# Who negates the imaginary operand: the projection through memory, or ScalarE chunk by chunk

## The chip, the cores and the metric

The kernel runs on one core of a Trainium2 chip. A core has five engines that run their own instruction streams and meet only at semaphores: TensorE (PE, matmuls; PEld is its weight load), VectorE (DVE), ScalarE (ACT), GpSimd (POOL) and SyncE (SP). SyncE does nothing here but issue transfers; ScalarE issues some too, between its computations, on a queue of its own. The metric is the device time of one execution in microseconds.

## The reference

A recommender tower: embeddings and a 1024x2048 input go through two encoders (a real and an imaginary part), attention over four states, an output projection, an interference stage, a measurement, and a small top network. The two parts that matter here:

```
attn_r = out_r @ Wo_r.T + bo_r
attn_i = out_i @ Wo_i.T + bo_i
R = einsum('bnd,ned->bne', attn_r, int_Wr) - einsum('bnd,ned->bne', attn_i, int_Wi)
I = einsum('bnd,ned->bne', attn_r, int_Wi) + einsum('bnd,ned->bne', attn_i, int_Wr)
...
f = cos(phase) * strength[..., None]
sup_r = einsum('bijd,bjd->bd', f, R)
sup_i = einsum('bijd,bjd->bd', f, I)
```

The minus in R is made by multiplying with a negated copy of `attn_i`, so that both products add up in one PSUM bank. Each number is carried as two parts, a rounded high part and the low rest, and each product is three matmuls (high by high, low by high, high by low).

## The kernel before

Two phases follow each other, with a barrier between them.

**The projection** (`output_projection_phase`, from L897). The 1024 rows with 4 states are 8 tiles of 512 columns. A tile has two components (c = 0 real, c = 1 imaginary), each with four feature blocks of 128. For each component TensorE fills four PSUM banks (48 matmuls). ScalarE reads a bank with the bias as the high part (`attn_hi`, L1040), VectorE makes the low part (`attn_lo`, L991), and ScalarE stores two blocks at a time, a pair, to memory (`attn_scratch`, L1031), the high part and then the low part. `attn` has one place for each block, so a component waits until the stores of the last have landed (`attn_stored`). VectorE's queue goes: low parts of a component, then the split of the next tile's operand for that component (L984, L986). Besides, the phase prepares three quarters of the interference weights in halves, one for each of tiles 1 to 6: SyncE loads a half into `wo_stage` (L948), ScalarE rounds it after its tile's last store (L1052), GpSimd subtracts (L966), and only then may SyncE load the next half. In SyncE's queue the next half stands ahead of the operand loads of a following tile (L939).

**The interference stage** (`interference_phase`, from L1060). Its 8 tiles have 8 chunks each (a state and a half of the features). SyncE loads a chunk of `a` into one of three places (L1133) when TensorE has used the one before in that place (`chunk_used`). ScalarE writes the negated imaginary part into the third slot of the same place (L1211), TensorE then does 24 matmuls (L1197). ScalarE copies the finished banks out (L1225); VectorE works on units of half a tile (`superpose`, from L1346) and ends each with a write of `sup` (L1385). SyncE stores `sup` of a tile two tiles behind the chunk loads, in the same queue (L1153), and VectorE waits for that store before it overwrites `sup` (L1384). ScalarE's negations stand at fixed places between its other work on a unit (L1289 to L1310): after `zero_states` and after `begin_f`, which both wait for VectorE, after the copies of banks, and after `first_guess`.

The lines of the loop that the prediction follows, beside the program below:

```
sp.wait_ge(int_split, j)                                        # L947, ahead of L948
act.wait_ge(attn_stored[et // 2], 32 * (2 * tile + c))          # L1038, ahead of every second read of a bank
pool.wait_ge(int_rounded, j + 1)                                # L965
```

Of the kernel before, what the change touches and what calls it, by code (L numbers as in the profile page):

```python
# [7 lines left out]
F32 = mybir.dt.float32  # L8
# [6 lines left out]
P = 128  # L15
# [881 lines left out]
def output_projection_phase(nc, t, scr, int_w):  # L897
    with ExitStack() as ctx:
# [7 lines left out]
        o_stage = sb("o_stage", [P, 2, DK, NB])  # L906
        o = [sb("o_hi", [P, 2, DK, NB], F32R), sb("o_lo", [P, 2, DK, NB], F32R)]
        attn = [sb("attn_hi", [P, DK, NB], F32R), sb("attn_lo", [P, DK, NB], F32R)]
        stage = sb("wo_stage", [P, MATRIX])
        wo_bias = sb("wo_bias", [P, 2, DK])  # L910
        banks = ctx.enter_context(nc.psum_tensor("wo_banks", [P, 2 * DK, NB], F32))
# [11 lines left out]
        hi_out = sem("attn_hi_out")  # L923
        lo_out = sem("attn_lo_out")
        attn_stored = [sem(f"attn_stored{pair}") for pair in range(2)]

        block = ctx.enter_context(nc.Block())
        FILLS = 2 * DK
# [94 lines left out]
        @block.scalar  # L1023
        def _(act):
            act.wait_ge(bias_loaded, 16)

            def store(tile, c, pair):
                ks = slice(2 * pair, 2 * pair + 2)
                act.wait_ge(lo_out, FILLS * tile + DK * c + 2 * pair + 2)
                for part in range(2):  # L1030
                    act.dma_start(scr["attn"][tile, pair, c, part].rearrange("k p x -> p k x"),  # L1031
                                  attn[part][:, ks, :].bitcast(F32)).then_inc(attn_stored[pair], 16)

            def project(tile, c):
                for et in range(DK):
                    x = DK * c + et
                    if et % 2 == 0 and 2 * tile + c:
                        act.wait_ge(attn_stored[et // 2], 32 * (2 * tile + c))  # L1038
                    act.wait_ge(bank_full, FILLS * tile + x + 1)
                    act.activation(attn[0][:, et, :], banks[:, x, :], ACT.Identity,  # L1040
                                   bias=wo_bias[:, c, et:et + 1]).then_inc(hi_out, 1)
                    if et == 2:
                        store(tile, c, 0)
                store(tile, c, 1)

            for tile in range(ROW_TILES):
                for c in range(2):
                    project(tile, c)
                if 1 <= tile <= INT_HALVES:
                    j = tile - 1  # L1050
                    act.wait_ge(stage_loaded, 16 * (2 + j + 1))
                    act.activation(int_w.half(0, j // 2, j % 2), stage[:], ACT.Copy).then_inc(int_rounded, 1)  # L1052
            for pair in range(2):
                act.wait_ge(attn_stored[pair], 32 * 2 * ROW_TILES)


PAIRS = ((0, 1), (0, 2), (0, 3), (1, 2), (1, 3), (2, 3))
# [2 lines left out]
def interference_phase(nc, t, scr, strength, int_w, meas):  # L1060
    with ExitStack() as ctx:  # L1061
# [30 lines left out]
        banks = ctx.enter_context(nc.psum_tensor("ri_banks", [P, N, 2, D], F32))  # L1092

        a_loaded = [sem(f"a_loaded{j}") for j in range(A_PLACES)]
        a_negated = sem("a_negated")
        chunk_used = sem("chunk_used")
        last_loaded = sem("int_last_loaded")
        last_rounded = sem("int_last_rounded")
# [28 lines left out]
        @block.sync  # L1127
        def _(sp):
            def load_a(i):
                tile, n, kh = i // CHUNKS, i % CHUNKS // 2, i % 2  # L1130
                if i >= A_PLACES:
                    sp.wait_ge(chunk_used, i - A_PLACES + 1)
                sp.dma_start(a[:, i % A_PLACES, 0:2, :, :, :].rearrange("p c w k b -> p (c w) k b").bitcast(F32),  # L1133
                             scr["attn"][tile, kh, :, :, :, :, n * P:(n + 1) * P]
                             .rearrange("c w k p b -> p (c w) k b")).then_inc(a_loaded[i % A_PLACES], 16)

            def load_last(kh):
                if kh:
                    sp.wait_ge(last_split, kh)
                sp.dma_start(last_stage, t["int_w"][N - 1, :, kh * MATRIX:(kh + 1) * MATRIX]) \  # L1140
                    .then_inc(last_loaded, 16)

            for i in range(A_PLACES):
                load_a(i)
            load_last(0)
            load_a(A_PLACES)
            load_last(1)
            for i in range(A_PLACES + 1, CHUNKS * ROW_TILES):
                load_a(i)
                if i % CHUNKS == CHUNKS - 1 and i // CHUNKS >= 2:  # L1150
                    tile = i // CHUNKS - 2
                    sp.wait_ge(sup_done, 2 * (tile + 1))
                    sp.dma_start(scr["sup"][tile].rearrange("c p e -> p c e"), sup[:]).then_inc(sup_stored, 16)  # L1153
            for tile in range(ROW_TILES - 2, ROW_TILES):
                if tile == ROW_TILES - 1:
                    for m, name in enumerate(("w_Mr", "w_Mi")):
                        sp.wait_ge(ri_read, UNITS - 2 + m)
                        sp.dma_start(m_stage[m], t[name]).then_inc(m_loaded[m], 16)
                sp.wait_ge(sup_done, 2 * (tile + 1))
                sp.dma_start(scr["sup"][tile].rearrange("c p e -> p c e"), sup[:]).then_inc(sup_stored, 16)  # L1160
            sp.wait_ge(sup_stored, 16 * ROW_TILES)
# [18 lines left out]
        def _(pe):  # L1180
            TERMS = (((REAL, 0), (NEG_IMAG, 1)), ((REAL, 1), (IMAG, 0)))

            def products(tile, n):
                if tile:
                    pe.wait_ge(ri_out, 4 * (tile - 1) + 2 * (n // 2) + 2)
                for kh in range(2):
                    if tile == 0 and n == N - 1:
                        pe.wait_ge(last_split, kh + 1)
                    pe.wait_ge(a_negated, CHUNKS * tile + 2 * n + kh + 1)
                    place = (CHUNKS * tile + 2 * n + kh) % A_PLACES  # L1190
                    for c in range(2):
                        for k in range(KH):
                            for v, m in TERMS[c]:
                                for ap, wp in PARTS:
                                    at_first = kh == 0 and k == 0 and v == REAL and (ap, wp) == PARTS[0]
                                    at_last = kh == 1 and k == KH - 1 and v != REAL and (ap, wp) == PARTS[-1]
                                    last = pe.matmul(banks[:, n, c, :], a[:, place, v, ap, k, :],  # L1197
                                                     int_w.state[n][:, wp, KH * kh + k, m, :],
                                                     start=at_first, stop=at_last)
                    last.then_inc(chunk_used, 1)  # L1200
# [4 lines left out]

        @block.scalar
        def _(act):
            def negate(i):
                place = i % A_PLACES
                act.wait_ge(a_loaded[place], 16 * (i // A_PLACES + 1))  # L1210
                act.activation(a[:, place, NEG_IMAG, :, :, :].rearrange("p w k b -> p (w k b)"),  # L1211
                               a[:, place, IMAG, :, :, :].rearrange("p w k b -> p (w k b)").bitcast(F32),
                               ACT.Copy, scale=-1.0).then_inc(a_negated, 1)

            def round_last(kh):
                act.wait_ge(last_loaded, 16 * (kh + 1))
                act.activation(int_w.half(0, N - 1, kh), last_stage, ACT.Copy).then_inc(last_rounded, 1)
# [43 lines left out]
                               ACT.Copy, scale=scale).then_inc(m_rounded, 1)  # L1261

            act.wait_ge(consts_set, 5)
            for i in range(3):
                negate(i)
            act.activation(s_scaled[:].rearrange("p t i j -> p (t i j)"),
                           strength[:].rearrange("p t i j -> p (t i j)"), ACT.Copy, scale=1.0 / COS_SCALE) \
                .then_inc(s_done, 1)
            act.wait_ge(s_done, 1)
            round_last(0)  # L1270
            negate(3)
            round_last(1)
            negate(4)
            negate(5)
            read(0, 0, 0)
            read(0, 0, 1)
            for i in range(6, 9):
                negate(i)
            read(0, 1, 0)
            read(0, 1, 1)  # L1280
            squares(0)
            negate(9)
            first_guess(0)
            negate(10)
            chunk = 11
            for u in range(UNITS):
                tile, half = u // 2, u % 2
                more = tile + 1 < ROW_TILES
                zero_states(u)  # L1289
                if chunk < CHUNKS * ROW_TILES:  # L1290
                    negate(chunk)
                    chunk += 1
                if half == 0:
                    squares(u + 1)
                begin_f(u)
                if chunk < CHUNKS * ROW_TILES:
                    negate(chunk)
                    chunk += 1
                if half == 1 and more:
                    read(tile + 1, 1, 0)  # L1300
                    read(tile + 1, 1, 1)
                    squares(u + 1)
                if chunk < CHUNKS * ROW_TILES:
                    negate(chunk)
                    chunk += 1
                if u + 1 < UNITS:
                    first_guess(u + 1)
                if chunk < CHUNKS * ROW_TILES:
                    negate(chunk)
                    chunk += 1  # L1310
                if half == 0 and more:
                    read(tile + 1, 0, 0)
                    read(tile + 1, 0, 1)
# [533 lines left out]
def build(nc, t, out):  # L1847
    scr = {"u": nc.dram_tensor("u_scratch", [ALL_TILES, P, B], F32, kind="Internal").ap(),
           "h": nc.dram_tensor("h_scratch", [2 * ENC_TILES, P, B], F32, kind="Internal").ap()}
    scr["o"] = nc.dram_tensor("o_scratch", [ROW_TILES, HEADS, P, NB], F32, kind="Internal").ap()  # L1850
    scr["attn"] = nc.dram_tensor("attn_scratch", [ROW_TILES, 2, 2, 2, KH, P, NB], F32, kind="Internal").ap()
    scr["sup"] = nc.dram_tensor("sup_scratch", [ROW_TILES, 2, P, D], F32, kind="Internal").ap()
    encoders_phase(nc, t, scr)
    with nc.sbuf_tensor("strength", [P, ROW_TILES, N, N], F32) as strength:
# [69 lines left out]
```

## Time and profile before

| | us |
|---|---|
| median of three runs | 3182.31 (3182.02 to 3186.43) |
| the profiled execution's own time | 3182.75 |
| its span | 3180.9 |
| projection, first matmul to the next stage's first load | 2297.5 to 2512.5 |
| interference stage, first load to the end of its last unit | 2512.5 to about 2965 |

Busy over the whole span: TensorE 2949.1 us (93%), VectorE 1269.1 (40%), ScalarE 915.1 (29%), GpSimd 896.9 (28%). Most of TensorE's work is in the encoders and the attention, ahead of 2297; the two stages here are 21% of the span. The page's chain of what ended last only reaches back into the top network (5% of the span), so what limits these two stages is read from waits and from the order of time.

### The profile page before, as it was taken

How to read it: one execution, taken by the hardware profiler on the slowest of the kernel's cores; microseconds unless marked ns; L12 is line 12 of the kernel's file. 1: busy time of each engine (PE TensorE's matmuls, PEld its weight loads, DVE VectorE, ACT ScalarE, POOL GpSimd, SP SyncE). 2: the span in 40 equal slices, each digit the busy share in tenths (PEclk: the TensorE clock that was granted, in tenths of full speed). 3: DMA queues.
4: the chain of work that ended last, by engine and by line, in shares of the span. 5: the costliest groups of instructions: out<-in, count | busy, mean ns of one | idle time of the engine just before them, and what ended most of it. 6: DMA issues, size and time to landing. Idle time of an engine off the chain costs nothing. (4 is left out here: it accounts for less than half of the span.)

```text
span 3180.9 us, 34455 instructions
## 1 busy us (share of the span) xinstructions
PE 2949.1 (93%) x13136; PEld 2426.6 (76%) x13136; DVE 1269.1 (40%) x1217; ACT 915.1 (29%) x1175; POOL 896.9 (28%) x609
## 2 busy tenths in 40 slices
PE   8999999999999999999699999999798899995397
PEld 6888877888888888888588888888676677774375
DVE  4323455533323030000333433333354268989525
ACT  2000011100222020000455555555322244444323
POOL 5555555754554545443500000000011200000000
PEclk9999999999999999999899999999899999998698
DMA  5221234422544252221411001110377633232201
GB/s 179 75 74 69 73 114 163 139 73 69 189 159 166 94 175 73 76 74 48 141 53 53 31 27 48 53 53 26 92 266 263 218 90 99 85 98 66 80 21 34
DMA packets 212066, 316.20 MB, mean 99 GB/s; under 512 B 14881, under 2 KB 113185, under 8 KB 209570
## 3 DMA queue, kind: packets, MB, share of 16 engines
q1 hardware_dynamic: 179170, 229.27, 23.1%
q10 hardware_dynamic: 31808, 85.99, 7.0%
q8 instruction: 43, 0.70, 0.1%
q0 software_dynamic: 1024, 0.07, 0.0%
q14 instruction: 21, 0.17, 0.0%
HBM read 208.32 MB, written 106.96 MB: 99 GB/s over the span
## 5 line engine op out<-in xcount | busy, mean ns | idle before, releaser
L217 PE MATMUL ps<-mov_hi,w_hi 128*128 128x512 f32 x2176 | 674.3, 391 | 21.1 <-DVE mov_lo L351 13.7
L217 PE MATMUL ps<-mov_lo,w_hi 128*128 128x512 f32 x2176 | 671.1, 390 | 0.0
L217 PE MATMUL ps<-mov_hi,w_lo 128*128 128x512 f32 x2176 | 671.0, 390 | 0.0
L193 POOL TENSOR_TENSOR w_hi<-w_stage,zeros 128x512 fp32r<-128x512 f32 x272 | 379.8, 1396 | 668.7 <-PE ps L217 505.4
L217 PEld LDWEIGHTS ps<-mov_hi,w_hi 128*128 128x128 f32 x2176 | 408.5, 188 | 110.9 <-issue 13.5
L217 PEld LDWEIGHTS ps<-mov_lo,w_hi 128*128 128x128 f32 x2176 | 409.2, 188 | 85.3
L217 PEld LDWEIGHTS ps<-mov_hi,w_lo 128*128 128x128 f32 x2176 | 409.0, 188 | 85.3
L196 POOL TENSOR_TENSOR w_lo<-w_stage,w_hi 128x512 fp32r<-128x512 f32 x272 | 425.7, 1565 | 21.3
L1197 PE MATMUL ri_banks<-int,a 128*128 128x512 f32 x1536 | 369.8, 403 | 37.8 <-ACT a L1211 37.8
L267 ACT ACTIVATE out_sb<-ps,bias_cols 128x1024 f32<-128x1024 f32 x68 | 76.0, 1117 | 1084.5 <-PE ps L217 1080.9
L1197 PEld LDWEIGHTS ri_banks<-int,a 128*128 128x128 f32 x1536 | 294.4, 193 | 113.2 <-ACT a L1211 24.2
L966 POOL TENSOR_TENSOR int<-wo_stage,int 128x2048 fp32r<-128x2048 f32 x6 | 29.6, 4941 | 894.3 <-ACT int L1052 894.3
L795 DVE TENSOR_TENSOR masked<-ps_x,same_row 128x1024 f32<-128x1024 f32 x64 | 78.4, 1224 | 336.6 <-PE ps_x L635 336.6
L365 DVE TENSOR_TENSOR dev<-out_sb,shift 128x1024 f32<-128x1024 f32 x30 | 41.5, 1384 | 398.9 <-ACT out_sb L267 398.9
L713 ACT ACTIVATE k_both<-banks,qk_bias 64x512 f32<-64x512 f32 x256 | 174.8, 683 | 72.5 <-PE banks L608 69.8
L781 DVE CAST sr_hi<-sr_stage 128x512 fp32r<-128x512 f32 x32 | 11.4, 420 | 341.4 <-DMA sr_stage<-u_scratch 341.4
L351 DVE TENSOR_TENSOR mov_lo<-load_sb,mov_hi 128x1024 fp32r<-128x1024 f32 x48 | 75.6, 1604 | 170.0 <-ACT mov_hi L302 169.5
L1017 PE MATMUL wo_banks<-o_hi,wo_hi 128*128 128x512 f32 x256 | 105.0, 410 | 39.8 <-DVE o_lo L986 39.8
L608 PE MATMUL banks<-sr_hi,qkv_hi 128*128 128x512 f32 x256 | 105.4, 412 | 27.1 <-DVE qkv_lo L770 21.1
L1545 POOL MEMSET top_averager<- 128x128 f32 x1 | 0.2, 204 | 434.4 <-POOLq L1061 434.4
L635 PE MATMUL ps_x<-k_both,q_cat 128*128 128x256 f32 x512 | 120.8, 378 | 0.0
L635 PEld LDWEIGHTS ps_x<-k_both,q_cat 128*128 128x128 f32 x512 | 96.8, 189 | 15.1
(205 smaller groups left out, 3980.9 us busy)
## 6 DMA issues: line engine op xcount, KB each, us to landing
w_stage<-in_w_enc SPq DMA_DIRECT2D x272, 256.0 KB, 3.0
u_scratch<-out_sb ACTq DMA_DIRECT2D x68, 512.0 KB, 2.6
a<-attn_scratch SPq DMA_DIRECT2D x64, 512.0 KB, 3.9
load_sb<-u_scratch SPq DMA_DIRECT2D x32, 512.0 KB, 5.2
h_scratch<-load_sb ACTq DMA_DIRECT2D x32, 512.0 KB, 4.9
load_sb<-h_scratch SPq DMA_DIRECT2D x32, 512.0 KB, 4.7
o_scratch<-o_sb SPq DMA_DIRECT2D x64, 256.0 KB, 2.0
o_stage<-o_scratch SPq DMA_DIRECT2D x32, 512.0 KB, 10.3
```

Of the source, the lines that this page charges most:

```text
L193: pool.tensor_tensor(w[0][:, q, :], w_stage[:, q, :], zeros[:], ALU.add) \
L196: pool.tensor_tensor(w[1][:, q, :], w_stage[:, q, :], w[0][:, q, :].bitcast(F32), ALU.subtract).then_inc(w_split, 1)
L217: last = pe.matmul(ps[:, j, half * HALF:(half + 1) * HALF], w[wp][:, q, kk * P:(kk + 1) * P], mov[mp][:, k, half * HALF:(half + 1) * HALF] ...
L267: act.activation(out_sb[:, j, :], ps[:, j, :], ACT.Identity, bias=bias[:, bass.ds(tile, 1)]).then_inc(tile_out, 1)
L351: dve.tensor_tensor(mov[1][:, k, :], load_sb[:, k % PLACES, :], mov[0][:, k, :].bitcast(F32), ALU.subtract) \
L365: dve.tensor_tensor(dev[:], out_sb[:, j, :], shift[:], ALU.subtract).then_inc(centred, 1)
L608: last = pe.matmul(banks[:, x % BANKS, :], lhs, rhs, start=n == 0, stop=n == len(products) - 1)
L635: last = pe.matmul(ps_scores[:, g // 2, (g % 2) * 2 * P:(g % 2 + 1) * 2 * P], q_cat[:, et % 2, a, g, :], k_both[:, et % 2, a, :, g, :], st ...
L713: return act.activation(dst.rearrange("p g x -> p (g x)"), banks[src, (4 * et + m) % BANKS, :], ACT.Identity, scale=scale, bias=qk_bias[sr ...
L795: dve.tensor_tensor(masked[:].rearrange("p g m b -> p (g m) b"), ps_scores.rearrange("p k (x b) -> p (k x) b", b=GR), same_row[:].unsqueez ...
L1017: last = pe.matmul(banks[:, DK * c + et, :], wts[wp][:, c, k, et * P:(et + 1) * P], o[op][:, c, k, :], start=k == 0 and (wp, op) == PARTS[ ...
L1197: last = pe.matmul(banks[:, n, c, :], a[:, place, v, ap, k, :], int_w.state[n][:, wp, KH * kh + k, m, :], start=at_first, stop=at_last)
```

## The change

The projection gets two buffers, `neg_hi` and `neg_lo`, one block each. After the ordinary stores of a pair of the imaginary component, ScalarE takes its two blocks one after the other: it waits until the last negated stores have landed, negates both parts, and stores them to a third component of `attn_scratch`. The interference stage loads three components of a chunk and not two, TensorE waits for that load, and the 64 negations go from ScalarE's queue there. The phase ends when the negated stores have landed, too.

```diff
+        neg = [sb("neg_hi", [P, NB], F32R), sb("neg_lo", [P, NB], F32R)]
...
+                if c:
+                    for kk in range(KH):
+                        x = 4 * tile + 2 * pair + kk
+                        if x:
+                            act.wait_ge(neg_stored, 32 * x)
+                        for part in range(2):
+                            act.activation(neg[part][:], attn[part][:, 2 * pair + kk, :].bitcast(F32), ACT.Copy,
+                                           scale=-1.0).then_inc(negated, 1)
+                        for part in range(2):
+                            act.wait_ge(negated, 2 * x + part + 1)
+                            act.dma_start(scr["attn"][tile, pair, 2, part, kk], neg[part][:].bitcast(F32)) \
+                                .then_inc(neg_stored, 16)
...
+            act.wait_ge(neg_stored, 32 * 4 * ROW_TILES)
...
-                sp.dma_start(a[:, i % A_PLACES, 0:2, :, :, :].rearrange("p c w k b -> p (c w) k b").bitcast(F32),
+                sp.dma_start(a[:, i % A_PLACES, :, :, :, :].rearrange("p c w k b -> p (c w) k b").bitcast(F32),
...
-                    pe.wait_ge(a_negated, CHUNKS * tile + 2 * n + kh + 1)
-                    place = (CHUNKS * tile + 2 * n + kh) % A_PLACES
+                    i = CHUNKS * tile + 2 * n + kh
+                    place = i % A_PLACES
+                    pe.wait_ge(a_loaded[place], 16 * (i // A_PLACES + 1))
...
-            def negate(i):
-                place = i % A_PLACES
-                act.wait_ge(a_loaded[place], 16 * (i // A_PLACES + 1))
-                act.activation(a[:, place, NEG_IMAG, :, :, :].rearrange("p w k b -> p (w k b)"),
-                               a[:, place, IMAG, :, :, :].rearrange("p w k b -> p (w k b)").bitcast(F32),
-                               ACT.Copy, scale=-1.0).then_inc(a_negated, 1)
...
-    scr["attn"] = nc.dram_tensor("attn_scratch", [ROW_TILES, 2, 2, 2, KH, P, NB], F32, kind="Internal").ap()
+    scr["attn"] = nc.dram_tensor("attn_scratch", [ROW_TILES, 2, 3, 2, KH, P, NB], F32, kind="Internal").ap()
```

All calls of `negate` in the interference stage go as well.

ScalarE in the projection, the imaginary component of tile 1 and the rounding behind it, before (`attn_hi` and `attn_lo` are the two parts, `wo_stage` the weight half):

```order
L1040 ACTIVATE attn_hi<-wo_banks,wo_bias 128x512 [waits wo_bank_full,attn_stored0]
L1040 ACTIVATE attn_hi<-wo_banks,wo_bias 128x512 [waits wo_bank_full]
L1040 ACTIVATE attn_hi<-wo_banks,wo_bias 128x512 [waits wo_bank_full,attn_stored1]
L1031 DMA attn_scratch<-attn_hi 128x2x512 [waits attn_lo_out]
L1031 DMA attn_scratch<-attn_lo 128x2x512
L1040 ACTIVATE attn_hi<-wo_banks,wo_bias 128x512 [waits wo_bank_full]
L1031 DMA attn_scratch<-attn_hi 128x2x512 [waits attn_lo_out]
L1031 DMA attn_scratch<-attn_lo 128x2x512
L1052 ACTIVATE int<-wo_stage 128x2048 [waits wo_stage_loaded]
```

The same place now, from the first pair's stores to the second pair's (`neg_stored` is the landing of the last negated block):

```order
L1034 DMA attn_scratch<-attn_hi 128x2x512 [waits attn_lo_out]
L1034 DMA attn_scratch<-attn_lo 128x2x512
L1042 ACTIVATE neg_hi<-attn_hi 128x512 [waits neg_stored]
L1042 ACTIVATE neg_lo<-attn_lo 128x512
L1046 DMA attn_scratch<-neg_hi 128x512 [waits attn_negated]
L1046 DMA attn_scratch<-neg_lo 128x512 [waits attn_negated]
L1042 ACTIVATE neg_hi<-attn_hi 128x512 [waits neg_stored]
L1042 ACTIVATE neg_lo<-attn_lo 128x512
L1046 DMA attn_scratch<-neg_hi 128x512 [waits attn_negated]
L1046 DMA attn_scratch<-neg_lo 128x512 [waits attn_negated]
L1055 ACTIVATE attn_hi<-wo_banks,wo_bias 128x512 [waits wo_bank_full]
L1034 DMA attn_scratch<-attn_hi 128x2x512 [waits attn_lo_out]
```

Eight instructions have come between the first pair's stores and the read of the fourth bank, and the same eight stand behind the second pair's stores, ahead of the rounding.

ScalarE in the interference stage, one tile's worth of it (two units), before (`a<-a` is the negation, `ri<-ri_banks` the copy of banks):

```order
L1244 ACTIVATE mag<-ri_squares,zero_at 128x1024 [waits unit_done]
L1211 ACTIVATE a<-a 128x512 [waits a_loaded1]
L1252 ACTIVATE unit<-prod,strength,s_scaled 128x256 [waits first_cos]
L1252 ACTIVATE unit<-prod,strength,s_scaled 128x256 x3
L1211 ACTIVATE a<-a 128x512 [waits a_loaded2]
L1225 ACTIVATE ri<-ri_banks 128x1024 [waits ri_read,chunk_used] x2
L1233 ACTIVATE ri_squares<-ri 128x2048 [waits inverse_done,zero_done,ri_out]
L1211 ACTIVATE a<-a 128x512 [waits a_loaded0]
L1237 ACTIVATE ri_squares<-mag,tiny 128x1024 [waits mag2_done]
L1240 ACTIVATE ri_squares<-ri_squares 128x1024 [waits root_done]
L1211 ACTIVATE a<-a 128x512 [waits a_loaded1]
```

The same unit now:

```order
L1253 ACTIVATE mag<-ri_squares,zero_at 128x1024 [waits unit_done]
L1261 ACTIVATE unit<-prod,strength,s_scaled 128x256 [waits first_cos]
L1261 ACTIVATE unit<-prod,strength,s_scaled 128x256 x3
L1234 ACTIVATE ri<-ri_banks 128x1024 [waits ri_read,chunk_used] x2
L1242 ACTIVATE ri_squares<-ri 128x2048 [waits inverse_done,zero_done,ri_out]
L1246 ACTIVATE ri_squares<-mag,tiny 128x1024 [waits mag2_done]
L1249 ACTIVATE ri_squares<-ri_squares 128x1024 [waits root_done]
```

The four negations of a unit are gone and the rest keeps its order; the waits on `a_loaded` that they carried now stand on TensorE's first matmul of each chunk.

## Rows read from the trace of the kernel before

**Rows 1.** Windows: length, busy us (count) of each engine, granted clock, DMA share, GB/s

```profile
2297.50:2512.50 215.00, 186.92 (x768) 151.58 (x768) 101.23 (x96) 54.24 (x70) 29.66 (x7) 0.93 0.78 259
...
2640.20:2894.10 253.90, 231.60 (x962) 184.03 (x961) 223.61 (x242) 111.48 (x140) 0.00 (x0) 0.97 0.31 94
```

**Rows 2.** Waits in the projection, ScalarE's and SyncE's: total us, times, longest

```profile
ACT attn_hi L1040 <- PE wo_banks L1017: 74.3, 31, 22.5
ACT attn_hi L1040 <- DMA attn_scratch<-attn_lo: 69.5, 14, 10.7
...
SPq L948 <- POOL int L966: 116.5, 5, 23.8
```

**Rows 3.** SyncE in order of time, the first and fifth weight load that wait for GpSimd

```profile
2356.34 0.33 SPq L948 DMA_DIRECT2D wo_stage<-in_int_w  x1
...
2467.02 0.33 SPq L948 DMA_DIRECT2D wo_stage<-in_int_w  x1
```

**Rows 4.** One period in order of time: start, duration, engine, line, idle before and releaser

```profile
2410.61 0.33 SPq L948 DMA_DIRECT2D wo_stage<-in_int_w  x1
...
2423.82 1.23 DVE L984 CAST o_hi<-o_stage 128x2048 fp32r<-128x2048 f32 x1 [10.86 <-DMA o_stage<-o_scratch]
...
2428.73 0.37 ACTq L1031 DMA_DIRECT2D attn_scratch<-attn_hi  x1
2429.13 0.49 ACTq L1031 DMA_DIRECT2D attn_scratch<-attn_lo  x1
2429.66 0.69 ACT L1040 ACTIVATE attn_hi<-wo_banks,wo_bias 128x512 fp32r<-128x512 f32 x1 [3.62 <-DVE attn_lo L991]
2431.16 0.37 ACTq L1031 DMA_DIRECT2D attn_scratch<-attn_hi  x1
...
2432.13 1.92 ACT L1052 ACTIVATE int<-wo_stage 128x2048 fp32r<-128x2048 f32 x1 [1.78 <-DVE attn_lo L991]
...
2434.13 4.93 POOL L966 TENSOR_TENSOR int<-wo_stage,int 128x2048 fp32r<-128x2048 f32 x1 [23.55 <-ACT int L1052]
```

**Rows 5.** Prices: two negations; landings alone; late in the projection; within 2410:2420

```profile
2734.51 1.14 ACT L1211 ACTIVATE a<-a 128x512 fp32r<-128x512 f32 x2
...
o_scratch<-o_sb SPq DMA_DIRECT2D x64, 256.0 KB, 2.0
...
attn_scratch<-attn_hi ACTq DMA_DIRECT2D x4, 512.0 KB, 2.8
attn_scratch<-attn_lo ACTq DMA_DIRECT2D x4, 512.0 KB, 3.9
...
attn_scratch<-attn_lo ACTq DMA_DIRECT2D x1, 512.0 KB, 11.9
```

**Rows 6.** The projection's two ends: stores of tiles 0 and 6, first rounding, end

```profile
2326.87 0.37 ACTq L1031 DMA_DIRECT2D attn_scratch<-attn_hi  x1
...
2349.36 1.92 ACT L1052 ACTIVATE int<-wo_stage 128x2048 fp32r<-128x2048 f32 x1 [1.78 <-DVE attn_lo L991]
...
2483.93 0.37 ACTq L1031 DMA_DIRECT2D attn_scratch<-attn_hi  x1
...
2512.49 2.00 SPq L1133 DMA_DIRECT2D a<-attn_scratch  x3
```

**Rows 7.** Interference stage: the wait in total, one tile in time, the chunk loads

```profile
DVE sup L1385 <- DMA sup_scratch<-sup: 26.0, 6, 4.6
...
2711.77 40.82 PE L1197 MATMUL ri_banks<-int,a 128*128 128x512 f32 x168 [2.59 <-ACT a L1211]
...
2720.37 1.23 DVE L1337 TENSOR_TENSOR ri_squares<-ri_squares,mag 128x1024 f32<-128x1024 f32 x1 [0.46 <-ACT ri_squares L1240]
...
2741.98 0.58 SPq L1153 DMA_DIRECT2D sup_scratch<-sup  x1
...
2747.25 0.69 DVE L1385 TENSOR_TENSOR sup<-prod 128x512 f32<-128x512 f32 x1 [4.57 <-DMA sup_scratch<-sup]
...
a<-attn_scratch SPq DMA_DIRECT2D x64, 512.0 KB, 3.9
```

More of the change, by code:

```diff
@@ L925, in output_projection_phase @@
         attn_stored = [sem(f"attn_stored{pair}") for pair in range(2)]
+        negated = sem("attn_negated")
+        neg_stored = sem("neg_stored")
         block = ctx.enter_context(nc.Block())
@@ L1094, in interference_phase @@
         a_loaded = [sem(f"a_loaded{j}") for j in range(A_PLACES)]
-        a_negated = sem("a_negated")
         chunk_used = sem("chunk_used")
@@ L1263, in _ @@
             act.wait_ge(consts_set, 5)
-            for i in range(3):
-                negate(i)
             act.activation(s_scaled[:].rearrange("p t i j -> p (t i j)"),
@@ L1270, in _ @@
             round_last(0)
-            negate(3)
             round_last(1)
-            negate(4)
-            negate(5)
             read(0, 0, 0)
             read(0, 0, 1)
-            for i in range(6, 9):
-                negate(i)
             read(0, 1, 0)
@@ L1281, in _ @@
             squares(0)
-            negate(9)
             first_guess(0)
-            negate(10)
-            chunk = 11
             for u in range(UNITS):
@@ L1289, in _ @@
                 zero_states(u)
-                if chunk < CHUNKS * ROW_TILES:
-                    negate(chunk)
-                    chunk += 1
                 if half == 0:
@@ L1295, in _ @@
                 begin_f(u)
-                if chunk < CHUNKS * ROW_TILES:
-                    negate(chunk)
-                    chunk += 1
                 if half == 1 and more:
@@ L1302, in _ @@
                     squares(u + 1)
-                if chunk < CHUNKS * ROW_TILES:
-                    negate(chunk)
-                    chunk += 1
                 if u + 1 < UNITS:
                     first_guess(u + 1)
-                if chunk < CHUNKS * ROW_TILES:
-                    negate(chunk)
-                    chunk += 1
                 if half == 0 and more:
```

## The prediction

> **What bounds the kernel now.** I read the windows by stage first, then the waits of the projection, then SyncE's queue, then one tile of the projection in order of time, and last the interference stage. The reader is to see two stages with different limits.
>
> The projection takes 215 us from its first matmul to the next stage's first load [rows 1]. TensorE is busy for 186.92 us of it, but no engine is the limit: a loop through four of them is. SyncE waits 116.5 us in five waits for GpSimd's subtraction [rows 2], because the load of the next half of the interference weights stands in its queue ahead of the next tile's operand loads. Those five loads leave between 2356.34 and 2467.02, that is four periods of 27.7 us [rows 3]. Inside a period [rows 4]: SyncE issues at 2410.61; VectorE gets the operand at 2423.82 and splits it before it touches the second component's low parts; so ScalarE's store of that component's first pair is issued only at 2428.73, s for short. ScalarE then needs 3.4 us to its rounding of the weights at 2432.13, which takes 1.92 us, GpSimd follows at 2434.13 for 4.93 us, and at 2439.06 SyncE may issue again. Everything ScalarE does between s and its rounding lengthens the period one for one.
>
> The interference stage runs five tiles in 253.9 us, 50.8 us each, with VectorE busy 223.61 us [rows 1]. VectorE stands still in it for one thing: six waits of 26.0 us in all for the store of `sup` [rows 7], which SyncE issues late (2741.98, landing for VectorE at 2747.25) because it stands behind a chunk load that waits for TensorE. TensorE in turn is late since it waits for negations that ScalarE keeps behind its own waits for VectorE, 2.59 us before the 168 matmuls at 2711.77 [rows 7].
>
> **What the change does in the interference stage.** 64 negations leave ScalarE's queue and TensorE waits for the load itself. Without the negation waits TensorE needs at most its seven chunks in 40.82 us plus one more, 40.82 x 8/7 = 46.7 us a tile, a slow stretch of the clock included [rows 7]. VectorE needs 50.8 less 4.3 of waiting (26.0 over six), 46.5 us, and where the waits go a small one of 0.46 us for ScalarE comes back, as it stands in the units that do not wait for the store [rows 7]: 47.0. So the stage becomes VectorE's, by a narrow margin: 26.0 - 6 x 0.46 = **23 us gained**. Each chunk's load grows from 512 to 768 KB. It lands in 3.9 us now [rows 7]; 256 KB more, at the 1.5 us that separate two 512 KB landings (below), make 4.7. It is hidden by the two chunks ahead, 11.7 us of matmuls. If that cover were gone the 23 us would be too. At the stage's start the first load lands 0.8 us later and 0.6 us of negation goes: nothing. Bounds: 0, if TensorE stays late, to 28, if the small waits don't return. I take 23.
>
> **What it does in the projection.** For every tile, in the second component, ScalarE negates four features tile by tile, each as a high and a low part, and stores both, into one pair of buffers. So each reuse waits until the last pair has landed, and what stands behind the wait on ScalarE is the read of the fourth PSUM bank, the second pair's stores, the rounding and the whole next tile; GpSimd, SyncE, VectorE and TensorE wait behind these.
>
> Prices: two back-to-back 128x512 negations take 1.14 us; a 256 KB store of SyncE lands 2.0 us after its issue; in the unloaded part of the stage the high store lands after 2.8 us and the low one, issued 0.4 us later, after 3.9 us, so 1.5 us behind the first: they queue [rows 5]. Issuing a pair takes 0.9 us [rows 4]. The chain from s, after both ordinary stores are issued at s+0.9: negate to s+2.1; issue to s+3.0; these land behind the ordinary pair (s+4.3) and half as big, so at s+4.3+1.5 = s+5.8; second negation to s+6.95, issue to s+7.9; then the fourth bank's read, and its store 1.5 us later as now (2429.66 to 2431.16), at s+9.4. The second pair repeats it: landing at s+9.4+5.8 = 15.2, negation, issue, end at **s+17.4**, where s+3.4 stands now. That is 14.0 us a tile.
>
> Is s itself moved? It hangs on VectorE's wait for the operand load, which hangs on the burst, so it stays some 17 us behind SyncE's issue, and the negations lie wholly behind it, after the burst. The four periods grow from 27.7 to 41.7: 4 x 14.0 = 56 us. Ahead of the first: tile 0's store at 2326.87 [rows 6] plus 17.4 is 2344.3; tile 1's first component, now at ScalarE's own pace, and the landing of its two stores take 2.1+4.3 to the first read of the second component and 9.2 to its store (third read behind the second store's landing at 4.6+4.3), 2353.5; plus 17.4 is 2370.9, against 2349.36 now [rows 6]: 21.5 us. Behind the last: from tile 6's store at 2483.93 to the stage's end at 2512.49 are 28.6 us now [rows 6]; then 17.4 + 1.9 rounding + 9.2 + 17.4 and some 1.9 for the last landing, 47.8: 19.2 us. Together **97 us lost**. TensorE stays ahead of ScalarE in all of it: a component is 186.92/16 = 11.7 us of matmuls [rows 1], two of them in a period of 41.7.
>
> Bounds. Below: if nothing queues and a negated pair lands 2.0 us after its last issue (s+4.5 for s+5.8), 1.3 us go from two landings a tile, 21 us in eight tiles: 76. The bare work, four times 1.14+0.9 a tile, is 65 us in eight tiles; it can't be a gain, since ScalarE has no step less here. Above: under the burst the low store took 11.9 us for 3.9 [rows 5]; 8 us on one of the two landings of each tile is 64 more, 161. I take 97, from the unloaded row, since s lies behind the burst.
>
> One rule bears on the lower bound. For the row's 2.0 us of a 256 KB store the Trainium skill (DMA: Bandwidth & Descriptors, Anatomy of one DMA) has a fixed 2.0 us, mostly the confirmation from the target memory, plus bytes over 436 GB/s, fitted on another path than ScalarE's: 2.6 us. By it the lower bound's landing would be s+5.1 and the loss 87 and not 76; the row says 2.0, and the row decides.
>
> **Sum.** 97 - 23 = +74 us on the profiled execution's 3182.75: **3257 us**. The median of the runs is 3182.31, 0.4 us away; I leave that out.
>
> **The rivals.**
> - The negated stores do not queue behind the ordinary ones. For: two issues may overlap in 16 engines. Against: 2.8 and 3.9 [rows 5]. +76-23: 3236 us. 17%.
> - The queues load up: 17 MB more in the stage whose DMA share is 0.78 already [rows 1], and landings go toward the 11.9 us. Against: the stage also gets longer, and the store part of a tile lies behind the burst. Half the upper bound's excess, +32: 3289 us; all of it, 3321. 17%.
> - The interference stage gains nothing: bigger loads, and TensorE's 46.7 against VectorE's 47.0 leaves hardly any slack, so the `sup` store stays late. 3182.75+97 = 3280 us. 12%.
> - Not slower: ScalarE stood idle 161 us in the projection (74.3 of it for TensorE, 69.5 for stores, the rest for VectorE [rows 2]), and the negations fit into that. It decides if something other than ScalarE's end of tile sets SyncE's issue, at a period above 41.7 us. Then only the 23 us count: 3160 us. The 116.5 us of SyncE [rows 2] speak against it. 4%.
>
> **How the numbers follow.** The forecast itself has 50%, with 3240 to 3275 as its own range. To hold 8 in 10 the range takes in the first and third rivals and the nearer half of the second: 3222 to 3305. About 0.2%, 6.4 us, is what a measurement of this kernel can tell from no change; only the last rival lies below it. Faster 0.03, same 0.01, slower 0.96.
>
> **What would show it.** In the changed profile SyncE's weight loads should stand about 42 us apart, ScalarE should show two waits a tile for the negated stores, of 2 to 3 us each, and the stage should last some 312 us. VectorE's waits for the `sup` store should be gone and five tiles of the interference stage take about 235 us. The prediction is wrong if the weight loads keep under 35 us, or if the waits for the negated stores are near 10 us, or if VectorE still waits for that store.

## The result and the profile after

The changed kernel takes 3251.6 us (median of 4 runs, 3247.7 to 3253.1), the kernel before 3182.5 in the same comparison: a ratio of 1.0213, 95% interval 1.0195 to 1.023. The profiled execution took 3251.62, with a span of 3249.8. Slower, as forecast, by 69 us where 74 were predicted. By stretches of the two traces, cut at the same events:

| stretch | before | after | difference | predicted |
|---|---|---|---|---|
| start to the first weight load that waits for GpSimd | 2356.3 | 2373.6 | +17.3 | +21.5 |
| four periods, to the fifth such load | 110.7 | 157.2 | +46.6 | +56 |
| from there to the first chunk load | 45.5 | 63.9 | +18.4 | +19.2 |
| interference, to the last store of `sup` | 456.5 | 434.4 | -22.2 | -23 |
| last store of `sup` to the end (code unchanged) | 211.9 | 220.7 | +8.8 | 0 |

The two stages by windows, after (length, busy us and count of PE, PEld, DVE, ACT, POOL, granted clock, DMA share, GB/s), the second one from one store of `sup` to the fifth behind it, as in [rows 1]:

```profile
2296.00:2594.72 298.72, 193.00 (x768) 154.31 (x768) 100.30 (x96) 89.28 (x134) 27.75 (x6) 0.81 0.73 242
2718.54:2943.66 225.12, 222.89 (x962) 180.16 (x961) 213.34 (x225) 88.31 (x96) 0.00 (x0) 1.00 0.51 152
```

The projection has become 84 us longer with the same matmuls and fewer gigabytes a second (242, 259 before). ScalarE works 35 us more in it, for 64 negations. TensorE's granted clock is lower there (0.81 for 0.93), but ScalarE waits less for TensorE than before (next rows), so that isn't what the stage lost. In the interference stage TensorE now stands still for 2 us of 225, and its granted clock went from 0.97 to 1.00. These 225 us are five tiles of TensorE, 45.0 us each, which runs ahead of VectorE here: VectorE did 225 instructions in them, for 242 in the five tiles before. VectorE's own tile is read below.

The waits of the projection after, ScalarE's and SyncE's (total, times, longest), against [rows 2]:

```profile
ACT neg_hi L1042 <- DMA attn_scratch<-neg_lo: 71.9, 24, 5.3
ACT attn_hi L1055 <- DMA attn_scratch<-attn_lo: 70.3, 16, 10.0
...
ACT attn_hi L1055 <- PE wo_banks L1020: 34.3, 9, 22.4
...
SPq L951 <- POOL int L969: 177.4, 5, 36.2
```

ScalarE's new wait for its own negated stores is 71.9 us, and half of its idle time for TensorE went (74.3 to 34.3), since it is later now. (A third of the 24 waits, the 1.76 us ahead of a tile's third block, fall into time in which ScalarE waits for VectorE and issues the next ordinary stores anyway.) SyncE's wait for GpSimd grew by 61 us in five waits, 12.2 us each. SyncE's weight loads, against [rows 3], and the first chunk load:

```profile
2373.64 0.33 SPq L951 DMA_DIRECT2D wo_stage<-in_int_w  x1
...
2530.87 0.33 SPq L951 DMA_DIRECT2D wo_stage<-in_int_w  x1
2594.72 3.50 SPq L1148 DMA_DIRECT2D a<-attn_scratch  x3
```

Four periods of 39.3 us, for 27.7. One of them on ScalarE in order of time, from s (2430.32, the issue of the second component's first pair) to the rounding, against [rows 4]; start, duration, and in brackets the idle time before with what ended it:

```profile
2430.32 0.37 ACTq L1034 DMA_DIRECT2D attn_scratch<-attn_hi  x1
2430.72 0.50 ACTq L1034 DMA_DIRECT2D attn_scratch<-attn_lo  x1
2431.26 0.63 ACT L1042 ACTIVATE neg_hi<-attn_hi 128x512 fp32r<-128x512 f32 x1 [7.88 <-DVE attn_lo L994]
...
2432.45 1.00 ACTq L1046 DMA_DIRECT2D attn_scratch<-neg_lo  x1
2435.86 0.63 ACT L1042 ACTIVATE neg_hi<-attn_hi 128x512 fp32r<-128x512 f32 x1 [3.44 <-DMA attn_scratch<-neg_lo]
2436.40 0.61 ACT L1042 ACTIVATE neg_lo<-attn_lo 128x512 fp32r<-128x512 f32 x1
2436.52 0.33 ACTq L1046 DMA_DIRECT2D attn_scratch<-neg_hi  x1
2437.04 0.33 ACTq L1046 DMA_DIRECT2D attn_scratch<-neg_lo  x1
2437.41 0.69 ACT L1055 ACTIVATE attn_hi<-wo_banks,wo_bias 128x512 fp32r<-128x512 f32 x1 [0.40 <-ACT neg_lo L1042]
2438.92 0.38 ACTq L1034 DMA_DIRECT2D attn_scratch<-attn_hi  x1
...
2444.70 0.63 ACT L1042 ACTIVATE neg_hi<-attn_hi 128x512 fp32r<-128x512 f32 x1 [3.68 <-DMA attn_scratch<-neg_lo]
...
2446.26 1.92 ACT L1067 ACTIVATE int<-wo_stage 128x2048 fp32r<-128x2048 f32 x1 [0.40 <-ACT neg_lo L1042]
```

The rounding starts at s+15.9 (s+3.4 before, s+17.4 predicted). Within it there are two real waits, 3.44 and 3.68 us, for the store of the pair just negated.

In the interference stage VectorE's waits (total, times, longest) and the ends of two units, against [rows 7] (a unit is half a tile; the two orders of ScalarE shown for this stage under the change are one unit each):

```profile
DVE sup L1372 <- DMA sup_scratch<-sup: 1.9, 1, 1.9
```

```profile
2771.00 0.69 DVE L1372 TENSOR_TENSOR sup<-prod 128x512 f32<-128x512 f32 x1
2772.14 1.22 DVE L1324 TENSOR_TENSOR ri_squares<-ri_squares,mag 128x1024 f32<-128x1024 f32 x1 [0.45 <-ACT ri_squares L1249]
...
2794.49 0.69 DVE L1372 TENSOR_TENSOR sup<-prod 128x512 f32<-128x512 f32 x1
```

Of 26.0 us of waiting for the store 1.9 are left; a unit takes 23.5 us, so a tile 47.0, and the small wait of 0.45 stands in this unit as in most. Those are the numbers predicted. The stores of `sup`, which follow TensorE's pace through the chunk loads ahead of them, stand 44.5 us apart at first and 47.0 at the end of the window (2896.68 and 2943.66): TensorE can't run ahead any farther, and VectorE is the stage's limit now.

### The profile page after: what moved, and what is told of

Read it like the earlier page. It is cut to its first block and busy times, and to the rows that moved or that the text cites. A ratio compares the mean times of both kernels' runs of the same rounds, so it can differ in the third digit from the quotient of the medians.

```text
span 3249.8 us, 34518 instructions
## 1 busy us (share of the span) xinstructions
PE 2948.1 (91%) x13136; PEld 2427.1 (75%) x13136; DVE 1268.5 (39%) x1217; ACT 917.0 (28%) x1175; POOL 896.2 (28%) x609
## 5 line engine op out<-in xcount | busy, mean ns | idle before, releaser
L217 PE MATMUL ps<-mov_hi,w_hi 128*128 128x512 f32 x2176 | 674.8, 391 | 18.7 <-DVE mov_lo L351 12.2
L1213 PE MATMUL ri_banks<-int,a 128*128 128x512 f32 x1536 | 358.1, 395 | 28.7 <-DMA a<-attn_scratch 26.4
L1020 PEld LDWEIGHTS wo_banks<-o_hi,wo_hi 128*128 128x128 f32 x256 | 52.0, 203 | 117.9 <-DVE o_lo L989 88.7
```

The lines of the kernel that those rows point to most:

```text
L217: last = pe.matmul(ps[:, j, half * HALF:(half + 1) * HALF], w[wp][:, q, kk * P:(kk + 1) * P], mov[mp][:, k, half * HALF:(half + 1) * HALF] ...
L1020: last = pe.matmul(banks[:, DK * c + et, :], wts[wp][:, c, k, et * P:(et + 1) * P], o[op][:, c, k, :], start=k == 0 and (wp, op) == PARTS[ ...
```

## The experiments

Each ratio is to the kernel before on the same chip (medians there 3185 to 3187 us).

**1. The projection's part alone.** The changed projection, and in the interference stage two components a load and ScalarE's 64 negations, as before.

```diff
-   sp.dma_start(a[:, place, :, ...], scr["attn"][tile, kh, :, ...])       # three components
+   sp.dma_start(a[:, place, 0:2, ...], scr["attn"][tile, kh, 0:2, ...])   # and negate(i) on ScalarE
```

> The projection of the changed kernel (negates, stores a third component), the interference stage of the kernel before (loads two components, ScalarE negates). Theory A (ScalarE's chain is longer in the projection, and the gain of the interference stage is TensorE's freedom from ScalarE) and theory B (17 MB more traffic slow the projection) both expect the projection to take about 299 us as in the changed kernel, against 215, and the interference stage to show the six waits of 26 us for the sup store again: some 3265 us. If the projection were only 215 us, the loss of the changed kernel would sit elsewhere.

Measured: 3272.6 us, ratio 1.0263 (1.0246 to 1.028), which is 84 us. VectorE's waits in the interference stage (total, times, longest):

```profile
DVE sup L1401 <- DMA sup_scratch<-sup: 25.7, 6, 4.5
```

From the first of all weight loads to the first chunk load pass 287.6 us (2313.78 to 2601.34), 286.5 in the change and 202.8 in the kernel before. The loss is the projection's, and the `sup` waits are back as in [rows 7].

**2. The interference part alone.** The old projection; TensorE waits for two loads, and nothing is negated.

```diff
+   sp.dma_start(a[:, place, NEG_IMAG, ...], scr["attn"][tile, kh, IMAG, ...]).then_inc(a_loaded[place], 16)
-   pe.wait_ge(a_negated, CHUNKS * tile + 2 * n + kh + 1)
+   pe.wait_ge(a_loaded[place], 32 * (i // A_PLACES + 1))
```

> The projection of the kernel before; the interference stage of the changed kernel, but the third part of each chunk is loaded by a second transfer from the imaginary component, so its sign is not turned: the same bytes and waits, no negation anywhere. Theory A: TensorE no longer waits, the sup store goes out early, VectorE sets 47 us a tile: 22 us less than before, 3160 us. The rival (the larger loads take the gain back, or TensorE's stalls don't hold VectorE) expects 3175 to 3183 us.

Measured: 3164.8 us, ratio 0.9936 (0.992 to 0.9953), a gain of 20 us, with the waits gone:

```profile
DVE sup L1359 <- DMA sup_scratch<-sup: 1.8, 1, 1.8
```

The two halves, +2.63% and -0.64%, add up to +1.99%, and the whole change's +2.13% lies within their intervals: no third effect of the change is needed.

**3. Four pairs of buffers.** The change, but in tiles 0 to 4 the four features go to four places (borrowed from memory that is free in this phase), so that three of four waits go; the number of negations and stores stays.

```diff
-                        if x:
+                        if x and (tile > 4 or pair == kk == 0):
                             act.wait_ge(neg_stored, 32 * x)
...
-                            act.activation(neg[part][:], ...
+                            act.activation(neg_at(x, part), ...
```

> The changed kernel, with four pairs of buffers for the negated blocks in tiles 0 to 4 (they lie in interference weights that are not filled yet) and the single pair in tiles 5 to 7. Bytes, stores and negations are the same; in tiles 0 to 4 ScalarE no longer waits for a landing between blocks. Theory A: the stretch from the first ordinary store to the rounding falls from 15.9 to about 11.8 us in these tiles, the weight loads stand some 35 us apart and not 39, and the whole is 20 us faster: 3231 us. Theory B (traffic): no change, 3250 us, since the same bytes go.

Measured: 3231.3 us, ratio 1.0141 (1.0124 to 1.0158), some 23 us better than the change by the ratios. SyncE's weight loads:

```profile
2365.58 0.33 SPq L951 DMA_DIRECT2D wo_stage<-in_int_w  x1
...
2469.66 0.33 SPq L951 DMA_DIRECT2D wo_stage<-in_int_w  x1
```

Three periods of 34.7 us. From s to the rounding are 11.0 us there (2417.51 to 2428.47) for 15.9 with one pair and 3.4 without negations. So of the 12.5 us that each tile loses there, 4.9 go with the waits for the pair, and 7.6 stay with the negations and the issues.

**4. A quarter of the bytes.** Experiment 1 with only 128 of 512 columns of each negated block stored.

```diff
-  act.dma_start(scr["attn"][tile, pair, 2, part, kk], neg[part][:]...)
+  act.dma_start(scr["attn"][tile, pair, 2, part, kk, :, 0:P], neg[part][:, 0:P]...)
```

> The kernel e1 (changed projection, old interference stage), but only a quarter of the columns of each negated block is stored: 4 MB and not 17; the negations, the number of stores and all waits stay. The negated copies in memory are read by nobody here. Theory A: the waits shrink only by the time that the bytes take, about 1 us each of two a tile, so 10 to 20 us less than e1's ratio of 1.026. Theory B (traffic): three quarters of e1's 85 us come back, 64 us.

Measured: 3257.4 us, ratio 1.022 (1.0203 to 1.0237), 13 us less than experiment 1 by the ratios. Median landings of these stores, first in the change, then here (KB each, us):

```profile
attn_scratch<-neg_hi ACTq DMA_DIRECT2D x32, 256.0 KB, 3.2
attn_scratch<-neg_lo ACTq DMA_DIRECT2D x32, 256.0 KB, 3.3
```

```profile
attn_scratch<-neg_hi ACTq DMA_DIRECT2D x32, 64.0 KB, 2.7
attn_scratch<-neg_lo ACTq DMA_DIRECT2D x32, 64.0 KB, 2.4
```

A quarter of the bytes lands only 0.5 to 0.9 us sooner, and the weight loads are still 37.5 us apart, for 39.5 in experiment 1. Most of the cost is not in the 13 MB that are gone here, which gave back 13 of 84 us. The number of stores and of packets (221283 in the traces of both experiments) stayed, so a price of those isn't separated from the waits. The Trainium skill (DMA: Bandwidth & Descriptors, Anatomy of one DMA) has, for transfers issued by GpSimd, a fixed part of about 2.0 us and bytes over 436 GB/s on top; as an estimate, that makes 0.45 us between these two sizes. The trace agrees in kind, with 0.5 to 0.9 us.

**5. The rounding ahead of the negations.** In the change, ScalarE rounds the interference weights right behind the ordinary stores of the second component's first pair, and no longer behind the tile's last store.

```diff
+                if c and pair == 0 and 1 <= tile <= INT_HALVES:
+                    j = tile - 1
+                    act.wait_ge(stage_loaded, 16 * (2 + j + 1))
+                    act.activation(int_w.half(0, j // 2, j % 2), stage[:], ACT.Copy).then_inc(int_rounded, 1)
                 if c:
                     for kk in range(KH):
```

> The changed kernel, with ScalarE's rounding of the weights put ahead of the tile's first negation, behind the first pair's ordinary stores; waits, bytes and negations as they were. Theory A (the negations hurt since they stand ahead of the rounding, on the loop through GpSimd and SyncE): the weight loads come closer, until ScalarE's own work in a tile sets the period, some 32 us and not 39; 40 us less than the changed kernel, 3210 us. If ScalarE's own work and not the loop set the period already, nothing changes: 3250.

Measured: 3226.4 us, ratio 1.0125 (1.0108 to 1.0142): some 28 us better than the change by the ratios, where 40 would have been the whole way. The weight loads stand 35.3 us apart, where 32 were expected. SyncE's issue and one negation of the tile under it:

```profile
2431.84 0.33 SPq L951 DMA_DIRECT2D wo_stage<-in_int_w  x1
2432.22 5.30 SPq L942 DMA_DIRECT2D o_stage<-o_scratch  x3
```

```profile
2435.66 0.38 ACTq L1050 DMA_DIRECT2D attn_scratch<-neg_lo  x1
2447.86 0.63 ACT L1046 ACTIVATE neg_hi<-attn_hi 128x512 fp32r<-128x512 f32 x1 [12.23 <-DMA attn_scratch<-neg_lo]
```

SyncE issues sooner, and its burst now meets the negated stores: a store issued at 2435.66 has landed at 2447.86. This is the second rival of the prediction (its 11.9 us), which the change itself had escaped since there the negations come behind the burst. Over the projection ScalarE's waits for its negated stores come to 108.3 us here, for 71.9 in the change.

The same tile's first pair shows the opposite case. The rounding now stands between it and the ordinary stores, and SyncE's burst has not begun:

```profile
2428.19 0.34 ACTq L1050 DMA_DIRECT2D attn_scratch<-neg_lo  x1
2430.40 0.63 ACT L1046 ACTIVATE neg_hi<-attn_hi 128x512 fp32r<-128x512 f32 x1 [2.24 <-DMA attn_scratch<-neg_lo]
```

It is issued 3.5 us behind the low part's ordinary store (2424.68) and not 1.7 as in the change, and it lands 2.2 us after its issue and not 3.4.

**6. Both repairs together.** Experiment 3 and 5 in one kernel.

> e4 and e7 together: four pairs of buffers in tiles 0 to 4 and the rounding ahead of the negations. Theory A: without the waits ScalarE's work in a tile is some 8 us shorter than in e7, the period falls to about 29 us in the first five tiles, and the time is near 3185 us. If the two edits act on the same time, it is no better than the better of e4 (3231) and e7.

Measured: 3199.4 us, ratio 1.0036 (1.0024 to 1.0047). The weight loads are 29.0 us apart, as expected, and the first chunk load is at 2544.27, 50 us sooner than in the change. The 3185 us of theory A are missed by 14. The first chunk load is still 32 us behind the kernel before, 2512.49, and 26 of these come after the fifth weight load (71.7 us from there to the chunk load, 45.5 before), where the last three tiles have a single pair. 32 is more than the 22 us of the other stage: this kernel's negating in the projection doesn't pay either. Four pairs in all eight tiles were not tried.

**7. GpSimd negates.** The kernel before, with the 64 negations of the interference stage in GpSimd's program.

```diff
-  act.activation(a[:, place, NEG_IMAG, ...], a[:, place, IMAG, ...], ACT.Copy, scale=-1.0).then_inc(a_negated, 1)
+  pool.tensor_scalar(a[:, place, NEG_IMAG, ...], a[:, place, IMAG, ...], -1.0, None, ALU.mult).then_inc(a_negated, 1)
```

> The kernel before, but the 64 negations of the interference stage stand in GpSimd's queue, where nothing waits for VectorE. No negation in the projection and no additional bytes. Theory A (it is the place behind ScalarE's waits that costs, not the negation): TensorE does not stall, the sup waits go, 3160 us. Rival C: GpSimd's 64 negations of about 1.5 us slow VectorE's operations that run beside them; if each costs VectorE as much as it takes, 96 us, the kernel is slower than before, some 3230 us; if a tenth, 3170.

Measured: 3179.8 us, ratio 0.9976 (0.9965 to 0.9988), a third of the gain. The waits for `sup` are gone, but VectorE, which is the limit then, got slower. One form of its work, in the kernel before and here, 2640 to 2890 (busy us, mean ns), and below it GpSimd's negations here:

```profile
L1355 DVE TENSOR_TENSOR prod<-unit 128x1536 f32<-128x1536 f32 x10 | 17.6, 1759 | 0.3
```

```profile
L1343 DVE TENSOR_TENSOR prod<-unit 128x1536 f32<-128x1536 f32 x10 | 19.0, 1903 | 0.3
...
L1177 POOL TENSOR_SCALAR a<-a 128x512 fp32r<-128x512 f32 x41 | 84.5, 2062 | 157.9 <-DMA a<-attn_scratch 157.9
```

Over the whole span VectorE is busy 1288.7 us for 1269.1, for the same 1217 instructions: 20 us lost with GpSimd working beside it.

**8. Only the store of `sup` moved.** The kernel before; its seven first stores go from SyncE's queue, where each stood behind a chunk load that waits for TensorE, to ScalarE's. ScalarE goes on negating.

```diff
-                if i % CHUNKS == CHUNKS - 1 and i // CHUNKS >= 2:
-                    sp.wait_ge(sup_done, 2 * (tile + 1))
-                    sp.dma_start(scr["sup"][tile]..., sup[:]).then_inc(sup_stored, 16)
...
+                if half == 0 and tile:
+                    act.wait_ge(sup_done, 2 * tile)
+                    act.dma_start(scr["sup"][tile - 1]..., sup[:]).then_inc(sup_stored, 16)
```

> The kernel before, ScalarE still negates; only the stores of sup go from SyncE's queue, where they stand behind a chunk load that waits for TensorE, to ScalarE's queue behind zero_states, where the finished sup is ready. Theory A1 (VectorE's only loss in a tile is the late sup store): VectorE's 26 us of waits go, 47 us a tile, some 22 us less than before, as without negations. Theory A2 (TensorE, stopped twice a tile by negations that wait for VectorE, sets the pace): the sup waits go but the period stays near 50.8 us, VectorE then waits for ScalarE's squares or reads, and the time is that of before within 5 us.

Measured: 3161.7 us, ratio 0.9922 (0.9905 to 0.9938), 25 us faster than the kernel before, and some 90 faster than the changed one. TensorE, and the ends of VectorE's units:

```profile
2702.55 22.63 PE L1192 MATMUL ri_banks<-int,a 128*128 128x512 f32 x96 [1.18 <-ACT a L1206]
2726.05 22.32 PE L1192 MATMUL ri_banks<-int,a 128*128 128x512 f32 x96 [0.86 <-ACT a L1206]
```

```profile
2710.01 0.69 DVE L1383 TENSOR_TENSOR sup<-prod 128x512 f32<-128x512 f32 x1
2733.50 0.69 DVE L1383 TENSOR_TENSOR sup<-prod 128x512 f32<-128x512 f32 x1
```

TensorE still waits for negations, 1.18 and 0.86 us twice a tile, and it costs nothing: VectorE's unit takes the 23.5 us it takes in the changed kernel. So the 26 us of waits go when the store leaves that queue, with ScalarE negating as before.

**9. Both moves on the kernel before.** Experiment 8, and the rounding ahead of the second pair as in experiment 5, in the old projection.

> The kernel before with two moves and nothing of the change: the stores of sup on ScalarE's queue, as in the run that moved them alone (ratio 0.9922, some 25 us), and ScalarE's rounding of the weights put ahead of the projection's second pair, right behind the first pair's two stores, so at s+0.9 and not s+3.4. Theory A (in the kernel before, too, all that ScalarE does between s and its rounding lengthens SyncE's period one for one): the five weight loads stand 27.7 - 2.5 = 25.2 us apart, and the kernel gains 5 x 2.5 = 12 us more, to a ratio near 0.988. Theory B (the period is set by the transfers as much, which already take 0.78 of the queues' time): SyncE issues earlier but the operand load lands no earlier, the loads stay 27 to 28 us apart, and the ratio stays near 0.992.

Measured: 3160.5 us, ratio 0.9922 (0.9909 to 0.9936): no different in time from experiment 8, as far as the intervals (some 5 us either way) can tell. The weight loads stand 26.4 us apart, between the 25.2 of theory A and the 27 to 28 of theory B, and the first chunk load comes 6.1 us sooner than in experiment 8 (2504.61, 2510.72). Half of what ScalarE gave back is taken elsewhere, and the trace shows two places where it can go. GpSimd, VectorE and ScalarE in order of time:

```profile
2399.38 4.61 POOL L966 TENSOR_TENSOR int<-wo_stage,int 128x2048 fp32r<-128x2048 f32 x1 [21.33 <-ACT int L1047]
...
2400.57 4.50 DVE L984 CAST o_hi<-o_stage 128x2048 fp32r<-128x2048 f32 x1
```

```profile
2420.57 1.27 ACT L1040 ACTIVATE attn_hi<-wo_banks,wo_bias 128x512 fp32r<-128x512 f32 x2 [10.20 <-DMA attn_scratch<-attn_lo]
2423.05 0.69 ACT L1040 ACTIVATE attn_hi<-wo_banks,wo_bias 128x512 fp32r<-128x512 f32 x1 [1.20 <-DMA attn_scratch<-attn_lo]
```

GpSimd's subtraction now lies on the cast, which takes 4.50 us for 1.23 in [rows 4]; and ScalarE's wait for an ordinary store reaches 10.20 us in this period, under SyncE's burst. The second component's first store leaves at 2423.05, with the last of these reads: it waits for the first component's stores, issued at 2409.15 and 2411.58, and no longer for VectorE's split of the operand, which starts at 2416.74 and takes 2.29 us. How the loss divides between the two was not separated.

## Why the prediction was right, and where not

- **The loop, and that all ScalarE does between s and its rounding lengthens it:** right. The whole period grew with the chain (39.5 us in experiment 1), shrank with its waits (34.7 in experiment 3), and shortened when the negations left it (experiments 5 and 6). Experiment 9 bounds the rule: with the period near 26 us, taking 2.5 us out of ScalarE returned 1.3 (1.0 against the 27.4 of experiment 8).
- **The chain of 17.4 us:** mis-sized, 15.9. The first landing, at s+5.5, was nearly as priced (s+5.8). The main error is the step "negation to s+6.95, issue to s+7.9", which put the issue of a pair behind its negations. The trace shows the high part issued at 2436.52 while the low part is still being negated (2436.40 for 0.61 us), as the code allows, since that issue waits for the high part alone; the fourth bank's read starts at s+7.1 and not s+7.9. From a landing to the end of the pair's issue are 1.55 us, where 2.1 and 2.2 were priced: 1.2 us a tile, and the earlier first landing gives the other 0.3.
- **The four periods, 56 us:** 46.6, at 39.3 us each and not 41.7. In the period shown (SyncE at 2413.00, s at 2430.32), 17.3 us lie between SyncE's issue and s, for 18.1 before. The claim that s stays as far behind the issue was off by that 0.8 us (its "some 17 us" was 18.1 in its own rows), the chain by the other 1.5.
- **The two ends:** 17.3 and 18.4 for 21.5 and 19.2. Each holds two of the chains that were priced 1.5 us too long. Another 1.5 us of the first is no gain of the stage: the projection began that much sooner (first matmul at 2296.00, 2297.50 before). In the second, tile 6 took some back with the longest wait for a negated store, 5.3 us.
- **The waits:** two a tile, as said, but 3.4 to 3.7 us and not 2 to 3; the negated stores need 3.4 us after the low part's issue, and not the 2.0 of the lower bound nor the 2.6 beside it (whose sum comes to 86, not 87), which rules the first rival's price out. That they queue behind the ordinary pair, which this rival denies, shows in experiment 5: with the ordinary stores 1.8 us farther ahead, the same 256 KB land in 2.2 us.
- **The interference stage, 23 us:** 22.2, by the mechanism named. But the prediction took the negations as the cause, and they are one link of a ring: the late store holds VectorE, VectorE holds ScalarE's negations, these hold TensorE, TensorE holds the chunk loads, and behind these stands the next store. Experiments 2 and 7 broke it at the negations, experiment 8 at the store alone, and each time the waits went. A TensorE that runs ahead is one way to free SyncE's queue, and the dearer one.
- **The rest of the program at nothing:** missed. The top network, whose code is the same, took 8.8 us more in these two traces. It hid part of the projection's overestimate (82.3 for 97): without it the changed kernel would stand at 3243, between the forecast and the first rival's 3236. That the total came within 5 us is in part luck: the errors were -14.7 us in the projection, +0.8 in the interference stage and +8.8 here. By windows (columns as above), from the last store of `sup` to the end, before and after:

```profile
2969.02:3180.90 211.88, 167.75 (x704) 131.39 (x704) 82.61 (x95) 62.63 (x89) 12.30 (x5) 0.89 0.13 45
```

```profile
3029.09:3249.80 220.71, 172.27 (x704) 134.50 (x704) 84.92 (x95) 62.64 (x89) 11.85 (x5) 0.86 0.13 43
```

TensorE's granted clock, a mean of the two levels 1.2 and 2.4 GHz as a share of the upper, is lower over the stretch (0.86 for 0.89). In the nine experiments the same code took between 213.9 and 218.8 us there: the two traces compared here are the two ends of a spread that no edit aimed at. What sets it was not tried.

## What to carry to other kernels

Before work is moved off an engine that is seen to wait, look at what stands in the queue of the transfer that is waited for: here one store put on another queue gave the whole gain, with no byte more of traffic. Work moved into a stage that has idle engines is not free when it lands on a loop through several engines; price it by its place in the loop, and a small buffer that is reused after a store can cost a landing each time (here in two of four reuses, 3.4 to 3.7 us). A stage that comes after the change can move by some us without being touched, so a prediction within 0.3% isn't to be had from the edited stages alone.

## What the runs showed of the hardware

- A store's landing depended on what was in flight far more than on its size. Low parts of the negated blocks, of which every other one goes right behind the ordinary stores: 2.4 us for 64 KB and 3.3 us for 256 KB (medians, experiment 4 and the change). The same 256 KB with the ordinary stores 3.5 us ahead: 2.2 us; under SyncE's burst: 12.2 us (both experiment 5).
- A cast of VectorE that takes 1.23 us alone took 4.50 beside GpSimd's subtraction, and ended 1.08 us after it (2405.07 and 2403.99), that is, it waited for nearly all of it (experiment 9). The Trainium skill (SBUF — State Buffer, SBUF: two separate sides) has the pair of ports that GpSimd shares with some kinds of VectorE's instructions as an exclusive lock, where "the other fully blocks"; this row agrees.
- In experiment 7 both engines were slower beside each other: VectorE by 20 us over the 64 negations, and a negation of GpSimd took 2.06 us in the mean of a window and 1.49 at the least. Whether that is the same lock is not shown.
